# A graph attention layer: rings of masks split by sign, x and result by head, rows padded to 136

### What is the reference?

```python
h = jnp.maximum(_layernorm(x), 0.0)
h = (h @ W).reshape(n, HEADS, OUT_DIM)
e_src = jnp.einsum('nhd,hd->nh', h, att[:, :OUT_DIM])
e_dst = jnp.einsum('nhd,hd->nh', h, att[:, OUT_DIM:])
scores = leaky_relu(e_src[:, None, :] + e_dst[None, :, :], 0.2)
scores = jnp.where((adj > 0)[:, :, None], scores, -jnp.inf)
alpha = jax.nn.softmax(scores, axis=1)
return x + jnp.einsum('ijh,jhd->ihd', alpha, h).reshape(n, HEADS * OUT_DIM)
```

### What does the change do?

The buffers `signs` (2) and `mask` (4 pairs) become `plus` (8) and `minus` (4). ScalarE's and VectorE's comparisons are written into a plus buffer and masked in place; a comparison waits until TensorE is done with the step eight ago, a minus mask until it is done with the step four ago. `osb` holds two heads of x and result in place of a whole block of four, loaded and stored by head. Rows of weights and groups of sums stand 136 elements apart and not 130; the matmul still has 130 columns. The weight slots are filled with zero once at the start.

```diff
-    NC = 4
-    NB8 = 2
-    XB = SLOTT * 2 * 2 * GW * 2
+    NC = 8
+    NM = 4
+    XB = SLOTT * 2 * 2 * GP * 2
...
-        signs = sb("signs", [P, NB8, 2 * F], u8)
-        mask = sb("mask", [P, NC, 2, 2 * F], u8)
+        plus = sb("plus", [P, NC, 2 * F], u8)
+        minus = sb("minus", [P, NM, 2 * F], u8)
...
-        osb = sb("osb", [P, IT, C], f32)
+        osb = sb("osb", [P, 2, IT, D], f32)
...
-            return acc[:, k // 3, (k % 3) * GW:(k % 3) * GW + GW]
+            return acc[:, k // 3, (k % 3) * GP:(k % 3) * GP + GW]
...
+            pool.memset(wslot[:, :, :].rearrange("p s b -> p (s b)").bitcast(u32), 0).then_inc(const_rdy, 1)
...
-            def load_x(ib):
-                pool.dma_start(osb[:, :, :].rearrange("p (t b) c -> p t b c", b=2),
-                               x_t[:, bass.ds(ib * (IT // 2), IT // 2), :, :]).then_inc(x_in, 16)
-
-            def store_out(ib):
-                pool.dma_start(out_t[:, bass.ds(ib * (IT // 2), IT // 2), :, :],
-                               osb[:, :, :].rearrange("p (t b) c -> p t b c", b=2)).then_inc(o_st, 16)
-
-            pool.memset(osb[:, :, :], 0.0).then_inc(x_ok, 1)
+            def rows_of(t, g, b):
+
+                return t[:, bass.ds((g // H) * (IT // 2), IT // 2), b, bass.ds((g % H) * D, D)]
+
+            def load_x(g, buf):
+                for b in range(2):
+                    pool.dma_start(osb[:, buf, b::2, :], rows_of(x_t, g, b)).then_inc(x_in, 16)
+
+            def store_out(g, buf):
+                for b in range(2):
+                    pool.dma_start(rows_of(out_t, g, b), osb[:, buf, b::2, :]).then_inc(o_st, 16)
+
+            pool.memset(osb[:, 1, :, :], 0.0).then_inc(x_ok[1], 1)
+            load_x(0, 0)
+            pool.wait_ge(x_in, 32)
+            pool.sem_inc(x_ok[0], 1)
             pool.wait_ge(fin, 1)
-            load_x(0)
-            pool.wait_ge(x_in, 16)
-            pool.sem_inc(x_ok, 1)
-            with pool.Fori(1, NI) as ib:
-                hold(pool, fin, ib * H + 1)
-                store_out(ib - 1)
-                hold(pool, o_st, ib * 16)
-                load_x(ib)
-                hold(pool, x_in, ib * 16 + 16)
-                pool.sem_inc(x_ok, 1)
-            pool.wait_ge(fin, NI * H + 1)
-            store_out(NI - 1)
-            pool.wait_ge(o_st, NI * 16)
+            load_x(1, 1)
+            pool.wait_ge(x_in, 64)
+            pool.sem_inc(x_ok[1], 1)
+            with pool.Fori(0, NI * H // 2 - 1) as gp:
+                for buf in range(2):
+                    g = gp * 2 + buf
+                    hold(pool, fin, g + 2)
+                    store_out(g, buf)
+                    hold(pool, o_st, g * 32 + 32)
+                    load_x(g + 2, buf)
+                    hold(pool, x_in, g * 32 + 96)
+                    pool.sem_inc(x_ok[buf], 1)
+            for g in range(NI * H - 2, NI * H):
+                pool.wait_ge(fin, g + 2)
+                store_out(g, g % 2)
+            pool.wait_ge(o_st, NI * H * 32)
...
-                        hold(act, plus_rdy, n * BT + (tt + 1))
-                        cm = signs[:, tt % NB8, :].rearrange("p (f b) -> p f b", b=2)
+                        hold(act, steps, n * BT + (tt + 1))
+                        cm = plus[:, tt % NC, :].rearrange("p (f b) -> p f b", b=2)
...
-                                   acc[:, k, 0:m * GW].rearrange("p (a g) -> p a g", a=m),
+                                   acc[:, k, 0:m * GP].rearrange("p (a g) -> p a g", a=m)[:, :, 0:GW],
...
-                        dve.tensor_scalar(signs[:, tt % NB8, :].rearrange("p (f b) -> p f b", b=2)[:, :, 1],
+                        dve.wait_ge(steps, n * BT + (tt + 1))
+                        dve.tensor_scalar(plus[:, tt % NC, :].rearrange("p (f b) -> p f b", b=2)[:, :, 1],
...
-                        dve.wait_ge(steps, n * BT + (tt + 1))
                         if tt == BT - 1:
                             dve.wait_ge(adjT_rdy, ib * NT + (NT + 2))
-                        dve.scalar_tensor_tensor(out=mask[:, tt % NC, 0, :].bitcast(u32),
-                                                 in0=signs[:, tt % NB8, :].bitcast(u32),
+                        masked = plus[:, tt % NC, :].bitcast(u32)
+                        dve.scalar_tensor_tensor(out=masked, in0=masked,
                                                  scalar=wslot[:, s, XB:PKB].bitcast(u32)[:, j:j + 1],
                                                  in1=adjT[:, ib % 2, tb * BT + tt, :].bitcast(u32),
                                                  op0=ALU.bitwise_and, op1=ALU.bitwise_and).then_inc(plus_rdy, 1)
 
                     def minus_mask(tt):
-                        dve.wait_ge(plus_rdy, n * BT + (tt + 1 + NB8))
-                        dve.tensor_scalar(mask[:, tt % NC, 1, :].bitcast(u32), mask[:, tt % NC, 0, :].bitcast(u32),
+                        dve.wait_ge(plus_rdy, n * BT + (tt + 1))
+                        dve.wait_ge(steps, n * BT + (tt + 1 + NC - NM))
+                        dve.tensor_scalar(minus[:, tt % NM, :].bitcast(u32), plus[:, tt % NC, :].bitcast(u32),
...
-                    dve.wait_ge(x_ok, (g + (H - 1)) // H + 1)
-                    head = osb[:, :, :].rearrange("p r (h d) -> p r h d", h=H)[:, :, (g + (H - 1)) % H, :]
+                    dve.wait_ge(x_ok[1 - odd], g // 2 + 1)
+                    head = osb[:, 1 - odd, :, :]
...
-                        s, k, sl = tt // SLOTT, tt % SLOTT, tt % NC
+                        s, k = tt // SLOTT, tt % SLOTT
+                        masks = plus[:, tt % NC, :], minus[:, tt % NM, :]
...
-                                    mk = mask[:, sl, m, :].rearrange("p (f b) -> p f b", b=2)
+                                    mk = masks[m].rearrange("p (f b) -> p f b", b=2)
                                     rows = mk[:, (i // 2) * P:(i // 2 + 1) * P, b].bitcast(f8)
-                                    ins = pe.matmul(group(i), rows, wts[:, 2 * k + b, m, :], start=False,
+                                    ins = pe.matmul(group(i), rows, wts[:, 2 * k + b, m, 0:GW], start=False,
```

More of the change, by code:

```diff
@@ L37, in gat_kernel @@
     GW = 2 * G1
+    GP = 136
     DVE_CMP = (3, 5, 7)
@@ L96, in gat_kernel @@
             "p (r c) -> p r c", c=C)
-        scr = mask[:, :, :, :].rearrange("p a b c -> p (a b c)").bitcast(f32)
+        scr = plus[:, :, :].rearrange("p a b -> p (a b)").bitcast(f32)
         hn = scr[:, 0:2 * C].rearrange("p (b c) -> p b c", b=2)
@@ L105, in gat_kernel @@
         x32 = scr[:, 0:2 * 2 * 2 * CT * G1].rearrange("p (s m r g) -> p s m r g", s=2, m=2, g=G1)
-        osc = osb[:, :, :].rearrange("p a b -> p (a b)")
+        osc = minus[:, :, :].rearrange("p a b -> p (a b)").bitcast(f32)
         wext = osc[:, 0:KC * WE].rearrange("p (k c) -> p k c", k=KC)
@@ L171, in gat_kernel @@
         rden_rdy, num_rdy = sem("rden_rdy"), sem("num_rdy")
-        fin, pseq, x_ok = sem("fin"), sem("pseq"), sem("x_ok")
+        fin, pseq, x_ok = sem("fin"), sem("pseq"), [sem("x_ok0"), sem("x_ok1")]
         x_in, o_st, gate = sem("x_in"), sem("o_st"), sem("gate")
@@ L378, in _ @@
                         hi = packs[s][:, :, 0:XB].bitcast(f16).rearrange(
-                            "p k (r m g) -> p k r m g", m=2, g=GW)[:, :, :, m, 0:G1]
+                            "p k (r m g) -> p k r m g", m=2, g=GP)[:, :, :, m, 0:G1]
                         act.activation(hi, x32[:, s % 2, m, :, :].rearrange("p (k r) g -> p k r g", k=2),
@@ L567, in _ @@
             dve.wait_ge(h_rdy, NR + 2)
+            dve.wait_ge(const_rdy, 7)
             with dve.Fori(0, H * NCH // NPB) as c4:
@@ L589, in low_parts @@
                         parts = packs[s][:, :, 0:XB].bitcast(f16).rearrange(
-                            "p k (r m g) -> p k r m g", m=2, g=GW)[:, :, :, m, :]
+                            "p k (r m g) -> p k r m g", m=2, g=GP)[:, :, :, m, :]
                         dve.tensor_tensor(parts[:, :, :, G1:GW],
@@ L638, in at_body @@
                         if first and q == 3:
-                            epilogue(g, 2)
+                            epilogue(g, odd, 2)
                         plus_mask(2 * q + 1)
                         if first and q == 3:
-                            epilogue(g, 3)
+                            epilogue(g, odd, 3)
                         minus_mask(2 * q)
                         if first and q == 3:
-                            epilogue(g, 4)
+                            epilogue(g, odd, 4)
                         minus_mask(2 * q + 1)
@@ L652, in at_body @@
                         if first and q == 2:
-                            epilogue(g, 0)
+                            epilogue(g, odd, 0)
                         if q < 3:
@@ L656, in at_body @@
                         if first and q == 2:
-                            epilogue(g, 1)
+                            epilogue(g, odd, 1)
                         if first and q == 3:
-                            epilogue(g, 5)
+                            epilogue(g, odd, 5)
```

(14 more changed lines are left out.)

### What did one profiled run look like?

How to read it: one execution, slowest core, us unless ns; L and a number is a source line. 1 busy time by engine, 2 the same in 40 slices (tenths; PEclk the granted TensorE clock), 3 DMA queues, 4 the chain that set the end, 5 groups by cost and what they waited for, 6 DMA issues and landing times.

```text
span 2472.0 us, 96253 instructions
## 1 busy us (share of the span) xinstructions
PE 2144.3 (87%) x35416; PEld 2095.9 (85%) x35416; DVE 2045.5 (83%) x3451; ACT 1947.6 (79%) x2131; POOL 40.9 (2%) x62
## 2 busy tenths in 40 slices
PE   2750499999999999999999999999999999999997
PEld 1640499999999999989999899999999999999997
DVE  6678788888888888888888888888888888887676
ACT  1544688887888788888888888888888888889896
POOL 0002100000000000000000000000000000000000
PEclk9985699999999999999999999999999999999999
DMA  6865666667666666667666766666666766653222
GB/s 226 279 197 194 233 192 192 207 190 222 192 192 199 213 207 197 190 196 232 194 190 190 224 197 191 207 188 223 200 191 202 224 191 189 194 177 114 72 84 79
DMA packets 369591, 474.02 MB, mean 192 GB/s; under 512 B 17920, under 2 KB 282624, under 8 KB 369408
## 3 DMA queue, kind: packets, MB, share of 16 engines
q1 hardware_dynamic: 365056, 454.34, 58.4%
q0 software_dynamic: 4352, 16.78, 2.1%
HBM read 445.16 MB, written 25.89 MB: 191 GB/s over the span
## 4 chain that ended last, share of the span: by engine, by line
PE 42%; issue 16%; DVE 15%; ACT 14%; DMA 9%; DVEq 3%; ACTq 1%; SPq 0%; POOL 0%; POOLq 0%
PE acc L794 38%; ACT signs L398 11%; DMA wslot<-pack 8%; DVE mask L633 3%; DVE nat L480 3%; PE tp L730 2%; ACT accs L416 2%; DVE mask L625 2%; DVE accs L677 1%; PE acc L750 1%; DVE accs L673 1%; DVE signs L610 1%; DVE accs L682 1%; PE acc L737 1%; DVEq L625 1%
## 5 line engine op out<-in xcount | busy, mean ns | idle before, releaser
L398 ACT ACTIVATE signs<-srep,wslot 128x1024 int8<-128x1024 f32 x1664 | 1778.3, 1143 | 342.7 <-DVE mask L625 320.7
L794 PE MATMUL acc<-wslot,mask 128*128 128x130 f16 x32768 | 1977.3, 221 | 57.0 <-DVE mask L633 48.1
L794 PEld LDWEIGHTS acc<-wslot,mask 128*128 128x128 fp8e5 x32768 | 1920.8, 98 | 77.1 <-issue 75.4
L625 DVE SCALAR_TENSOR_TENSOR mask<-signs,wslot,adjT 128x512 uint32<-128x512 uint32 x1024 | 751.7, 749 | 342.3 <-ACT signs L398 253.1
L633 DVE TENSOR_SCALAR mask<-mask 128x512 uint32<-128x512 uint32 x1024 | 388.0, 419 | 0.0
L480 DVE TENSOR_SCALAR nat<-raw 128x2048 uint8<-128x2048 int32 x256 | 312.2, 1220 | 1.2 <-DMA raw<-in_adj_dram 1.2
L610 DVE TENSOR_SCALAR signs<-srep,wslot 128x1024 uint8<-128x1024 f32 x384 | 287.6, 749 | 0.0
L787 PE MATMUL acc<-zerob 128*128 128x1 bf16 x192 | 34.6, 180 | 185.7 <-ACT accs L416 149.0
L787 PEld LDWEIGHTS acc<-zerob 128*128 128x128 bf16 x192 | 22.1, 115 | 190.3 <-issue 190.1
L730 PE MATMUL tp<-identb,nat 128*128 128x128 bf16 x2048 | 156.3, 219 | 26.9 <-DVE nat L480 26.9
L486 DVE TENSOR_SCALAR adjT<-tp 128x1024 uint16 (+1 forms) x256 | 175.1, 684 | 0.2 <-PE tp L730 0.2
(11 more groups left out here) (85 smaller groups left out, 301.0 us busy)
## 6 DMA issues: line engine op xcount, KB each, us to landing
raw<-in_adj_dram SPq DMA_DIRECT2D x516, 512.0 KB, 4.7
wslot<-pack SPq DMA_DIRECT2D x516, 265.0 KB, 3.1
srep<-srow SPq DMA_DIRECT2D x33, 512.0 KB, 5.0
pack<-wslot SPq DMA_DIRECT2D x16, 530.0 KB, 3.1
pack<-raw SPq DMA_DIRECT2D x16, 530.0 KB, 3.4
adjT<-in_x_dram SPq DMA_DIRECT2D x4, 2048.0 KB, 18.3
osb<-in_x_dram POOLq DMA_DIRECT2D x8, 1024.0 KB, 7.9
out_dram<-osb POOLq DMA_DIRECT2D x8, 1024.0 KB, 6.1
```

The source lines that it names most:

```text
L398: ins = act.activation(cm[:, :, b].bitcast(mybir.dt.int8), srep[:, odd, :], ACT.Identity, bias=kd[:, 2 * k + b:2 * k + b + 1], scale=HUGE)
L625: dve.scalar_tensor_tensor(out=mask[:, tt % NC, 0, :].bitcast(u32), in0=signs[:, tt % NB8, :].bitcast(u32), scalar=wslot[:, s, XB:PKB].bit ...
L794: ins = pe.matmul(group(i), rows, wts[:, 2 * k + b, m, :], start=False, stop=False, skip_group_check=True)
```

### What were the times without the change?

| what | value |
|---|---|
| time, median of 3 | 2466.59 us |
| profiled execution | 2473.66 us, span 2472.0 us |
| busy: PE, DVE, ACT, POOL | 87%, 83%, 79%, 2% of the span |
| software DMA queue | 4352 packets, 16.78 MB, 2.1% of 16 engines' span |
| first operation of the epilogue, L673 | 1235 ns, 33 of them |
| from 2000 to 2464 us | PE busy 435.93 of 464 us, DVE 366.08, ACT 400.67 |

### Faster or slower?

New time over old: 0.9695, so faster.

The changed kernel takes 2391.09 us (median of 4 runs, 2389.59 to 2394.17), and the kernel before 2466.32 us beside it. The ratio is 0.9695, with a 95% interval of 0.9678 to 0.9712: 75 us less. The profiled execution has a span of 2390.9 us, against 2472.0, which is 81 us: the profiled execution of the kernel before took 2473.7 us and lies some 7 us above its median.

The account below looks back on a forecast made before the run. TensorE was taken to set the pace, busy 466 of 500 us. Gains of 56 us at head starts, 13 us of mask waits and 2 us of store, less 5 us, made 66 us off: 2400 us, range 2335 to 2445.

Parts of the forecast that it names:

- ScalarE's tie to VectorE: ScalarE, leading VectorE by only two buffers, reaches the copies late (320.7 us waited for plus masks); eight plus buffers end this.
- The wait at a head's start: At a head's first bank operations TensorE waits 2.2 us, 70 us over 32 heads; 80% of it, 56 us, is gained.
- The waits for masks: TensorE's waits for masks, about 1.6 us a head, mostly stay; a quarter of them, 13 us, is gained.
- The padding: The 130-column matmul stays at 60 ns, with no gain counted; if row distance matters, the time could be well lower.
- The small terms: At the end, a smaller last store gains about 2 us; short x and result pieces and one fill cost perhaps 5 us.
- The slower side: Short pieces, or POOL issuing them, delay loads and VectorE, adding 1.5 us a head while waits remain: 2515 us; chance 0.06.

### Why was the prediction right, and where its steps were not?

The prediction was 2400 us with a range of 2335 to 2445, and the time is 2391.1 us. The direction and size are right, but several terms of the sum were not, and they made up for one another. That the total came out within 9 us is in part luck.

**The main cause.** The kernel is faster because the ring of plus masks is eight deep. With the changed kernel's ring cut to four, and all else kept, it took 2463.3 us; with eight it takes 2391.1 us. That is 72 us, nearly the whole difference of 75. With eight buffers and comparisons at most six steps ahead it took 2395.6 us, so the lead up to six steps is what counts. The lead lets ScalarE compare on while VectorE is behind with the epilogue, and is there for the next late stretch: ScalarE had finished comparing for step 24 of a head 3.8 us before TensorE began that step in the kernel before, and 5.0 us in the changed one. The minus mask was ready 0.40 us ahead of TensorE there and is 1.57 us ahead now; at step 31 it was 2.41 and is 3.87. The ring bounds VectorE's half comparisons as well, and with four buffers VectorE waited 56.3 us for TensorE at them; what part of the 72 us is theirs was not measured.

**ScalarE's tie to VectorE.** The prediction said that ScalarE arrived late at the sums because it may lead VectorE by two buffers only. That it arrived late is true. The timeline of the kernel before shows the start of an odd head, the second of a pair (start, us, engine, group; in brackets the idle time before it):

```profile
757.55 6.35 ACT L398 ACTIVATE signs<-srep,wslot 128x1024 int8<-128x1024 f32 x6 [1.08 <-DVE mask L625]
...
763.81 2.17 ACT L416 ACTIVATE accs<-acc 128x390 f32<-128x390 f32 x6
...
764.43 0.16 PE L787 MATMUL acc<-zerob 128*128 128x1 bf16 x1 [1.24 <-ACT accs L416]
```

ScalarE compares until it starts the first copy at 763.81, and TensorE has been idle for 1.24 us. The same boundary in the changed kernel:

```profile
738.93 1.14 ACT L410 ACTIVATE plus<-srep,wslot 128x1024 int8<-128x1024 f32 x1
739.97 2.17 ACT L428 ACTIVATE accs<-acc 128x390 f32<-128x390 f32 x6
740.59 0.16 PE L800 MATMUL acc<-zerob 128*128 128x1 bf16 x1
```

There is no wait here now. But the tie was the smaller part of the reason: with ScalarE free of VectorE and a ring of four the kernel took 2463.3 us, ratio 0.9994, and the starts of the 16 odd heads still cost 21.7 us where they had cost 20.1; in the changed kernel they cost 2.2. The changed kernel with the old waits put back took 2478.2 us, so undoing the tie, with the waits of VectorE that go with it, is worth about 15 us, and the deeper ring 72. The reason is how far the comparisons may be ahead of TensorE.

**The wait at a head's start, the step that failed most.** The prediction took 2.2 us a head, 70 us in all, for waits on ScalarE's copies, and expected 56 us of them back. Summed from the start times of all matmuls, the two traces give back 20.3 us: 17.9 at the 16 odd heads and 2.4 at the 15 even ones (even heads are those at which the loop over pairs of heads goes round). The even heads kept about 56 us (54.9 to 57.9) in every kernel that was run, with 3.5 to 4.7 us between two matmuls at 14 of the 15. There the profile's list of waits names a copy or a mask, but neither is what TensorE waits for. The timeline of the kernel before at an even head:

```profile
694.47 2.17 ACT L416 ACTIVATE accs<-acc 128x390 f32<-128x390 f32 x6
...
697.26 0.16 PE L787 MATMUL acc<-zerob 128*128 128x1 bf16 x1 [3.41 <-ACT accs L416]
```

All six copies are over at 696.64, the first of them at about 694.9, and TensorE, which needs only the first to begin, starts at 697.26. In the records of TensorE's sequencer the branch at the end of the loop over pairs of heads took more than 1 us in 8 of 16 cases, up to 3.86 us, and the branch of the loop over blocks in 6 of 7, up to 3.89 us. These are the 14 even heads with the long gap; the fifteenth, where the loop over blocks ends and no branch goes back, has 1.49 us in the kernel before, like an odd head. The branch of the inner loop over bodies, 96 times, took 0.17 us on average and never more than 0.24. In each of the 14 gaps one transfer of 16 KiB on the profile's instruction queue starts 0.3 to 1.2 us in, and none in the gap at any other head; it is the same in every kernel that was run. No ring of masks could give that back. The Trainium skill, "Runtime: NRT & Kernel Launch", section "Instruction fetch mechanics", says that a taken branch whose target is outside the instructions held near must fetch them before it goes on. The records and the 14 transfers agree: the long loops pay and the short one doesn't. A kernel with shorter loops was not run.

**The waits for masks.** The prediction expected 13 us from these, as the epilogue and the stop for the copies stay. They do stay: at step 6 of a head the minus mask is ready 0.30 us ahead of TensorE before and 0.67 us now. But the idle time at the starts of the other steps fell by 30.4 us, from 48.1 to 17.7. What was missed is that the lead lost at a head's start was never made up before, as at steps 8, 16 and 24, where a body of eight steps begins, it was 0.45, 0.42 and 0.40 us, and that eight buffers let it recover.

**The padding.** The prediction left the matmul as it was, since no row showed that the distance between rows matters. It does: direct neighbours are 57.41 ns apart without padding and 56.67 ns with it. Over 32,767 distances that is 24 us, but it does not add up to time. Padding alone on the kernel before took 2460.4 us against 2465.9, ratio 0.9978, and the changed kernel with the padding undone 2396.6 us against 2391.1, a difference of 5.5 us that the noise allows to be nothing. In the first case most of the 24 us came back as waits: 14 us more at the starts of steps, 7 us more at zeroing and transposes and 3 us more at odd heads. In the second the granted clock was higher without the padding, 0.961 to 0.967 in four runs where the changed kernel had 0.956 to 0.958; why, stays open.

**The small terms.** 2 us were expected at the end from the smaller last store, and the part after the last matmul is 2.5 us shorter. 5 us were set against the gain for x in short pieces and one fill. With the changed buffers and the waits of before, leaving out those transfers gave 5.2 us, 2473.1 against 2478.2 us (8 us by the two ratios); what they cost in the changed kernel itself was not measured. The rest of what that kernel takes over padding alone, 10 to 13 us, lies in masking in place, the added waits on VectorE or what else differs between the two, and the prediction had no term for it.

**The slower side.** It was seen as short pieces adding 1.5 us to each head while the waits remain, 2515 us. The run nearest to it, the changed buffers and transfers with the waits of before, took 2478 us.

### What carries over to other kernels?

Where three engines work in a chain and one of them stops at regular places for other work, count how far the first may be ahead of the last, not of its neighbour, and make that deep enough that the lead lost at the stop grows back; here a ring of four left the time where it was and a lead of six steps gave nearly all. Before a wait at a loop's start is put down to the engine that the profile names, compare the end of that engine's work with the start of the next: if there is a gap of microseconds and it comes at every turn of one loop, look at the branch's own record and at the instruction queue. And a faster operation on the busiest engine is worth its full time only if the others can supply it at the new rate.

### What did the runs show of the hardware that was not expected?

The distance between rows matters for a matmul of unchanged width. With rows 260 bytes apart, the mean distance from a matmul's start to that of its direct neighbour was 55.8 to 57.5 ns for 11 of the 16 groups of sums and 59.4 to 60.3 ns for the other five. These are the groups whose weights start 4 bytes past a multiple of 8, counted from the start of the weight buffer, and which are second or third in their PSUM bank, 520 or 1040 bytes in. First groups of a bank with weights at the same places showed 55.8 to 57.4 ns, so neither alone is enough. With rows 272 and groups 544 bytes apart all are at 56.5 to 56.8 ns, a little more than the best of before. The Trainium skill, "SBUF — State Buffer", section "Specifications (TRN2)", states lines of 16 bytes in SBUF and of 8 bytes in PSUM, and a penalty for crossing to a new one. The places fit only in part: weights at 8 past a multiple of 16 were not slow, and 520 and 1040 bytes are whole lines of 8. Which of the two distances does it was not tried.

TensorE's clock falls after the long branches. In the kernel before, TensorE's granted clock was at its lower level, 1.2 GHz, in 16 stretches between 305 us and the last matmul, 75 us in all, and 14 of them, 68 us, lie within 2 us of the start of an even head, where TensorE had just been idle for some 4 us in the branch. At the one even head without the long gap it did not fall, nor at the odd heads, where TensorE had been idle for 1.5 us; the other two stretches begin some 15 us after an odd head's start. Two windows of the kernel before, just after an even and an odd head's start, show it (the window and its length, the busy time and instructions of matmuls, weight loads, VectorE, ScalarE and GpSimd, the granted clock, the DMA share, GB/s):

```profile
697.30:701.30 4.00, 4.00 (x48) 4.00 (x49) 2.86 (x6) 3.49 (x4) 0.00 (x0) 0.58 0.92 270
764.50:768.50 4.00, 4.00 (x74) 3.99 (x74) 2.52 (x5) 4.00 (x8) 0.00 (x0) 1.00 0.67 191
```

TensorE is busy all the time in both, but does 48 matmuls at a granted clock of 0.58 and 74 at 1.00. So an even head's branch costs more than its own 3.7 us. The changed kernel has 78 us at the lower level, much the same, in 17 stretches of which 12 lie so close to an even head's start; the one with padding undone has 41 us and the one with padding alone 61 us. As TensorE runs at half speed there, an estimate from these is that two profiles can differ by up to some 20 us for this reason alone, half of 78 less 41, and it is part of the time that matmuls within a step took over the regular spacing.
